# Where the denominator group stands among eight score slots of an attention kernel

## The diff under test

The denominator group moves from slot 7 to slot 4, three slots earlier for the same eight tiles. Sums, buffers and all other engines' programs are the same.

```diff
                     scores(n, i)
                     if i % HG == 2 and TILES * n + i >= 6:
                         values((TILES * n + i - 6) // HG)
-                    if i % 8 == 7 and TILES * n + i >= 15:
-                        denominators((TILES * n + i - 15) // 8)
+                    if i % 8 == 4 and TILES * n + i >= 12:
+                        denominators((TILES * n + i - 12) // 8)
                     if i == 21 and n and n % HG == 0:
                         fold_group(n // HG - 1)
```

## The computation

```python
x = x + xattn(layernorm(x), ctx, ctx, Wq, bq, Wk, bk, Wv, bv, Wo, bo)

# xattn, 16 heads of 32, 512 queries, 8192 keys
scores = einsum('bqhd,bkhd->bhqk', q, k) / sqrt(32)
probs  = softmax(scores, axis=-1)
out    = einsum('bhqk,bkhd->bqhd', probs, v)
```

## The kernel as it stood

| what | before |
|---|---|
| time, median of 3 | 3506.5 us |
| profiled execution: its time, its span | 3503.2 us, 3501.4 us |
| PE busy over the span | 3326.5 us (95%) |
| granted clock, 780 to 2900 us | 0.99 |
| score products L534 | 2048, mean 426 ns |
| max products L517 | 2048, mean 458 ns |
| value products L545 | 4096, mean 605 ns |
| denominator products L555 | 2048, mean 605 ns |
| exponentials L425 (ACT) | 2048, mean 598 ns |
| maxima L467 (DVE) | 1024, mean 1222 ns |
| pair sums L505 (POOL) | 512, mean 2378 ns |
| weight load of L534, idle before it, of that after the exponentials | 293.4 us, 260.1 us |

### One profiled run, no edit

One profiled execution on the slowest core, in us unless ns is written; L12 is line 12 of the kernel. 1 busy time (PEld: TensorE's weight loads), 2 busy tenths in 40 slices (PEclk: granted clock), 3 DMA queues, 4 the chain that ended last, 5 costly groups with the idle time before them and its releaser, 6 DMA issues. The chain is left out here.

```text
span 3501.4 us, 39504 instructions
## 1 busy us (share of the span) xinstructions
PE 3326.5 (95%) x15864; PEld 1793.9 (51%) x15864; DVE 1724.3 (49%) x1693; ACT 1652.6 (47%) x2727; POOL 1365.3 (39%) x573
## 2 busy tenths in 40 slices
PE   7999999969999999999999999999999996879899
PEld 5888888854443443443433443443443432734677
DVE  4222222217556556556556556556556532555343
ACT  3333333313555555555565565565565563257100
POOL 0000000022555555555555555555555564226100
PEclk9999999987999999999999999999999998979899
DMA  5555555563232232242242242242242202452011
GB/s 186 194 194 194 194 193 194 195 166 76 63 89 51 66 89 51 62 93 51 60 95 51 59 96 51 58 97 51 54 101 51 54 13 91 162 164 54 26 49 48
DMA packets 148067, 340.34 MB, mean 97 GB/s; under 512 B 12040, under 2 KB 78216, under 8 KB 134032
## 3 DMA queue, kind: packets, MB, share of 16 engines
q1 hardware_dynamic: 147888, 337.87, 34.5%
HBM read 216.19 MB, written 121.63 MB: 96 GB/s over the span
## 5 line engine op out<-in xcount | busy, mean ns | idle before, releaser
L467 DVE TENSOR_REDUCE tile_max<-ps_max 128x1 f32<-128x1024 f32 x1024 | 1228.6, 1222 | 824.4 <-PE ps_max L517 824.4
L425 ACT ACTIVATE prob<-ps_score 128x512 f32<-128x512 f32 x2048 | 1187.1, 598 | 843.4 <-PE ps_score L534 808.2
L505 POOL TENSOR_TENSOR pair<-prob 128x1024 f32<-128x1024 f32 x512 | 1217.7, 2378 | 926.8 <-ACT prob L425 926.8
L517 PE MATMUL ps_max<-kst,qst 96*128 96x512 f32 x2048 | 929.4, 458 | 37.4 <-ACT idr L412 27.4
L534 PE MATMUL ps_score<-qst,kst 97*128 97x512 f32 x2048 | 870.4, 426 | 27.3 <-ACT prob L425 9.5
L517 PEld LDWEIGHTS ps_max<-kst,qst 96*128 96x128 f32 x2048 | 391.3, 193 | 779.5 <-issue 612.1
L545 PE MATMUL ps_out<-prob,val 128*32 128x512 f32 x4096 | 545.5, 605 | 0.0
L534 PEld LDWEIGHTS ps_score<-qst,kst 97*128 97x128 f32 x2048 | 384.7, 188 | 293.4 <-ACT prob L425 260.1
L499 POOL MEMSET kst<- 1x24576 f32 x1 | 20.6, 20572 | 761.0 <-POOLq L236 761.0
L555 PE MATMUL ps_den<-pair,ones 128*32 128x512 f32 x2048 | 272.7, 605 | 1.3 <-POOL pair L505 1.3
L301 DVE TENSOR_TENSOR clo<-raw,chi 128x2048 fp32r<-128x2048 f32 x31 | 71.1, 2292 | 365.0 <-ACT chi L283 365.0
(11 more groups left out here) (205 smaller groups left out, 2371.1 us busy)
## 6 DMA issues: line engine op xcount, KB each, us to landing
kst<-k_split SPq DMA_DIRECT2D x96, 1024.0 KB, 11.8
raw<-in_ctx_t SPq DMA_DIRECT2D x32, 1024.0 KB, 6.0
k_split<-p_kh SPq DMA_DIRECT2D x128, 256.0 KB, 3.1
k_split<-p_kl SPq DMA_DIRECT2D x128, 256.0 KB, 3.4
v_cross<-p_val SPq DMA_DIRECT2D x32, 1024.0 KB, 5.1
val<-v_cross SPq DMA_DIRECT2D x32, 1024.0 KB, 17.7
e_raw<-in_expert_w SPq DMA_DIRECT2D x8, 1024.0 KB, 4.9
qst<-q_split SPq DMA_DIRECT2D x96, 64.0 KB, 12.2
```

What stands on the lines that cost most here:

```text
L425: act.activation(prob[:, tile % RING, :], ps_s[:, S % 2, :], ACT.Exp, scale=SCALE).then_inc(score_used, 1)
L467: dve.tensor_reduce(tile_max[:, n % 2, k // WIDE, k % WIDE:k % WIDE + 1], ps_m[:, 2 * (U % 2):2 * (U % 2) + 2, :].rearrange("p a k -> p (a ...
L505: pool.tensor_tensor(pair[:, k % 4], prob[:, s:s + 2, :], prob[:, s + 2:s + 4, :], ALU.add).then_inc(summed, 1)
L517: mm = pe.matmul(ps_m[:, 2 * (U % 2) + x % 2, :], qst[0:STACK, n % 3, t * P:(t + 1) * P], kst[0:STACK, n % 3, c * KC:(c + 1) * KC], start= ...
```

## Measured

Faster: a run takes 1.7% less time than it did.

The kernel takes 3445.62 us (median; 3444.96 to 3449.17) against 3507.11 us for the kernel before (median of four): a ratio of 0.9825, 95% interval 0.9814 to 0.9837, 61.5 us less. The forecast was 3427 us, 80 less than was measured before the change; the time lies in its range, and about three quarters of the forecast gain came.

What follows compares the result with a forecast made beforehand. TensorE's program order was taken to bound the cross attention, about 2060 us of the whole; 0.31 us less per round times 256 gives 79 us, nearly all on the path: 3427 us forecast, between 3412 and 3450 us eight times in ten.

Steps and rivals of the forecast that it cites:

- The cause of the gain: Cross attention: with two score banks a stretch's third slot waits for ScalarE's exponentials; stretches of two slots have no wait.
- The size of a round: Eight slots' stretches, between groups, sum to 4.75 us instead of 5.06, about 0.31 us less per round.
- The four-slot stretch: The stretch 7 to 2 starts with an odd slot as before and should keep its 2.47 us, waits included.
- The pair sum in time: The denominators' second pair sum should end near 3.8 us, before the group's turn at 4.6 us.
- times 256 that is 79 us, nearly all on the path: The 0.31 us per round counts in all 256 rounds, since TensorE leads everywhere in the cross attention.
- a late pair sum: Sum over 1.1 us later than reckoned, TensorE waiting before every denominator group: 3545 us at 0.15 us net per round; slower 0.05.

Runs made afterwards that it cites:

- half exponentials in the new order: The order after the change, each exponential taking 256 of 512 columns, the rest of the probabilities left at one: 3434.25 us in one run.

## Review

### Why the prediction was right, and what it left out

- **The cause of the gain, right.** The prediction said that TensorE is in front in this part, and that in the third of three consecutive slots it meets ScalarE: two score banks, and an exponential of 598 ns against some 470 ns a slot. The order before cut a round of eight slots into stretches (runs of slots between two groups) of 3, 4 and 1; the change cuts them into 4, 2 and 2, and the two short ones have no wait. That is the main cause of the measured 61.5 us. It was shown by moving the group alone: behind slot 5, which makes 3, 1 and 4, a round took 7.97 to 8.00 us and the kernel 3510.9 us; behind slot 0, which makes 2, 2 and 4, a round took 7.71 to 7.77 us and the kernel 3445.4 us, as after the change. With exponentials of 384 ns in place of 598 the three-slot stretch of the order before fell from 1.93 to 1.72 us, by what each exponential lost (one run).
- **The size of a round, right.** The forecast was 0.31 us less for a round; measured were about 0.32 us in a regular one (8.06 to 7.74). The four-slot stretch kept its waits, 2.48 us against 2.47.
- **The pair sum in time, right.** GpSimd's last sum for a denominator group was reckoned to end some 0.8 us before the group's new turn; the trace shows 0.78 us. The 79.9 us of idle time that the trace of before puts down to the pair sums were no wait for them: in the round read there the sum had ended 4.9 us before its group, and 90.6 us of the same idle time bear another name afterwards.
- **The step that failed: "times 256 that is 79 us, nearly all on the path".** Seven rounds hold a fold group, which sends the kept sums of four heads through a pair of max banks and after which VectorE needs 4.05 us (3.36 and 0.69) before TensorE may use the same max banks again. In those rounds the denominator group behind slot 7 had been work that filled this wait. Moved ahead of the fold, it fills nothing: the wait grew from 0.90 to 1.88 us, and TensorE's clock fell after it, to a mean of 0.60 of full over 4 us, by estimate 1.6 us more. A head with a fold came out 0.21 us longer (67.91 to 68.13 us) while the others fell by 2.44 us (65.13 to 62.69 us): 7 x 2.65 = 18.6 us, which is the gap between the forecast and the measured time (3445.6 less 3427). With the denominator group put back behind slot 7 in those seven rounds alone, the kernel took 3429.4 us, with a wait of 0.87 to 0.90 us and the clock at 1.00 after all seven folds; by the heads in the traces 7 x 2.29 = 16.0 of the 18.6 us came back. The remaining 2.6 us is near what seven rounds in the old order cost by themselves, 7 x 0.32 = 2.2 us; that was not tested apart. Of the 2.65 us a head, 0.98 us is the longer wait, and about 1.5 us the clock: with exponentials of 384 ns in the new order, two fold rounds kept the full clock after a wait of 1.90 us, and their heads were 1.5 us shorter than the five where it fell.
- **Luck in the range.** The only danger that the prediction weighed was a late pair sum, and it did not come. The folds were not in its sum; that the time still lies between 3412 and 3450 us, 4.4 us from the upper end, is owed to the width of the range.
- **A smaller miss.** The round with the shift of the maxima (once a head, four products that write the next head's row maxima into a score bank) gained 0.15 us, not 0.32 (8.67 to 8.52 us), about 5 us over 31 heads. It was offset by regular rounds that gained a little more than forecast. In one such round of each trace, the second score after the shift waits for ScalarE's copy of the shift, with 0.32 us of idle before its weight load in the order before and 0.55 us in the order after, and the stretch takes 2.55 us (three slots) and 3.26 us (four), 0.62 and 0.78 us more than without a shift. With exponentials of 384 ns the round in the new order fell from 8.52 to 8.32 us. No run moved the shift alone.

### What to carry to other kernels

Where an engine that runs ahead has filler work to place among products that alternate over a few banks, count the slots in each stretch between fillers. Here, with two banks, stretches of one and two slots had no wait, and one of four slots, which VectorE's maxima held anyway, collected the rest; whether it carries over to other numbers of banks was not tried. Before you multiply a saving by the number of rounds, look for the rounds that are different, and ask what the moved work was covering there; a rare round can keep the old order. The label of a wait is a clue to be tested: idle time that keeps its length under another name was never that wait.

### What the runs showed of the hardware that was not expected

After the change, a single idle of TensorE of 1.87 to 1.88 us was followed by the lower clock in all seven fold rounds. It need not be: in the four kernels that leave an idle of 1.87 to 1.90 us there, seven fold rounds each, the clock fell in 25 of 28 and stayed at 1.00 in three (one with the group behind slot 5, two with half exponentials in the new order). Idles of 0.87 to 0.90 us in the same place, in the three kernels that kept the denominator group behind the fold, were followed by it in none of 21. What decides between the 25 and the three, these runs do not show. Stretches of two microseconds after the change, the wait ending at 1621.73 (columns: stretch, length, busy us and count of PE, PEld, DVE, ACT, POOL, then the granted clock, DMA share, GB/s):

```profile
1620.00:1622.00 2.00, 0.27 (x1) 0.27 (x2) 1.97 (x3) 0.49 (x1) 1.43 (x1) 1.00 0.00 0
1622.00:1624.00 2.00, 2.00 (x6) 0.98 (x5) 1.97 (x2) 1.08 (x2) 0.93 (x1) 0.68 0.00 0
1624.00:1626.00 2.00, 2.00 (x10) 0.33 (x9) 0.00 (x0) 0.60 (x1) 0.00 (x0) 0.50 0.03 8
1626.00:1628.00 2.00, 2.00 (x12) 0.81 (x12) 1.23 (x1) 1.15 (x2) 0.58 (x1) 0.97 0.00 0
```

TensorE was busy for 0.27 us of the first stretch, still at 1.00; the clock fell within the second, when it was already at work again, and in the third it stood at 0.50, the lower of its two levels (1.2 of 2.4 GHz). So most of the price was paid after the wait, about 1.5 us, more than the 0.98 us by which the wait grew.

The Trainium skill, "TensorE: Matmul & The Clock Gate", section "What's actually happening", says that the array's clock has two states, half rate when it has been idle and full rate when it has been busy; the 0.50 and the 1.00 of the stretches above agree, and the values between them are means over a stretch in which it changed.
